# Context attention: first-pass scores of an even and an odd head in two 64-row tiles at once

**Trace summary.** One profiled execution on the slowest core, in us unless ns is written; L12 is line 12 of the kernel. 1 busy time (PEld: TensorE's weight loads), 2 busy tenths in 40 slices (PEclk: granted clock), 3 DMA queues, 4 the chain that ended last, 5 costly groups with the idle time before them and its releaser, 6 DMA issues. The chain is left out here.

```text
span 2531.6 us, 25699 instructions
## 1 busy us (share of the span) xinstructions
PE 1878.7 (74%) x8310; PEld 1099.7 (43%) x8310; DVE 1196.3 (47%) x3710; ACT 703.9 (28%) x1052; POOL 469.1 (19%) x587
## 2 busy tenths in 40 slices
PE   6888888889988669755966596619999943333994
PEld 3232333233345325523542354217888842222773
DVE  4668778866645455545555554630101135552011
ACT  2465555555610131123112211302222210000220
POOL 3322322231000120022003101233112011112302
PEclk8999999999989678867977797759999975555997
DMA  5542232223021401150105021306565521112442
GB/s 157 62 61 39 39 45 33 39 39 52 1 61 57 52 15 58 31 53 28 56 22 51 28 69 23 37 14 218 179 199 190 172 69 34 34 33 82 151 132 77
DMA packets 175092, 176.64 MB, mean 70 GB/s; under 512 B 24038, under 2 KB 163179, under 8 KB 174959
## 3 DMA queue, kind: packets, MB, share of 16 engines
q1 hardware_dynamic: 163087, 157.37, 27.6%
q0 software_dynamic: 9440, 15.28, 2.3%
q10 hardware_dynamic: 2432, 2.36, 0.3%
HBM read 120.68 MB, written 15.07 MB: 54 GB/s over the span
## 5 line engine op out<-in xcount | busy, mean ns | idle before, releaser
L1892 DVE TENSOR_REDUCE ctxat_mx<-banks 128x1 f32<-128x512 f32 x512 | 335.1, 687 | 143.5 <-PE banks L1640 141.1
L1810 ACT ACTIVATE ctxat_probs<-banks 128x1024 f32<-128x1024 f32 x256 | 260.8, 1024 | 176.8 <-PE banks L1661 155.5
L1094 PE MATMUL banks<-mx_w,mx_hidden 128*128 128x256 f32 (+1 forms) x1120 | 251.2, 382 | 4.0 <-ACT mx_hidden L1107 1.2
L1082 PE MATMUL banks<-mx_xt,mx_w 128*128 128x256 f32 (+1 forms) x992 | 239.4, 400 | 9.1 <-DMA mx_b<-in_m_b 9.1
L1107 ACT ACTIVATE mx_hidden<-banks,mx_b 128x256 f32<-128x256 f32 (+1 forms) x248 | 121.0, 488 | 442.7 <-PE banks L1082 442.7
L1640 PE MATMUL banks<-ctxat_ks,ctxat_qs 99*128 99x512 bf16 x512 | 192.3, 393 | 60.1 <-DVE ctxat_mx L1892 57.0
L1094 PEld LDWEIGHTS banks<-mx_w,mx_hidden 128*128 128x128 f32 (+1 forms) x1120 | 202.8, 184 | 46.1 <-ACT mx_hidden L1107 10.1
L121 PE MATMUL banks<-ident,n 128*128 128x128 f32 x160 | 39.4, 428 | 237.9 <-DVE n L112 237.9
L1082 PEld LDWEIGHTS banks<-mx_xt,mx_w 128*128 128x128 f32 x992 | 191.4, 194 | 52.3 <-issue 14.4
L1661 PE MATMUL banks<-ctxat_qs,ctxat_ks 101*128 101x512 bf16 x512 | 156.0, 386 | 0.9 <-ACT ctxat_probs L1810 0.7
L1640 PEld LDWEIGHTS banks<-ctxat_ks,ctxat_qs 99*128 99x128 bf16 x512 | 49.7, 97 | 246.0 <-DVE ctxat_mx L1892 186.7
(11 more groups left out here) (424 smaller groups left out, 2866.4 us busy)
## 6 DMA issues: line engine op xcount, KB each, us to landing
mx_w<-in_m_w SPq DMA_DIRECT2D x62, 1024.0 KB, 7.0
ctxat_ks<-ctxat_kp SPq DMA_DIRECT2D x96, 128.0 KB
ctxat_qs<-ctxat_qp SPq DMA_DIRECT2D x96, 128.0 KB, 5.7
results<-mx_res SPq DMA_DIRECT2D x62, 128.0 KB, 1.7
cmix_wg<-in_gate_w SPq DMA_DIRECT2D x60, 128.0 KB, 2.2
cmix_wu<-in_up_w SPq DMA_DIRECT2D x60, 128.0 KB, 2.4
cmix_wd<-in_down_w SPq DMA_DIRECT2D x60, 128.0 KB, 2.4
at_ks<-at_kp SPq DMA_DIRECT2D x48, 128.0 KB, 5.4
```

Of the source, the lines that this page charges most:

```text
L1082: ins = nc.tensor.matmul(m.ps[:, 2 + n % 4, 0:rows], k["w1"][:, i % 2, c, f * P:(f + 1) * P], k["xt"][:, i % 2, c, :], start=(c == 0), sto ...
L1094: ins = nc.tensor.matmul(m.ps[0:tiles[t], 6 + u % 2, 0:D], k["hidden"][:, i % 2, f, starts[t]:starts[t] + tiles[t]], k["w2"][:, i % 2, f, ...
L1810: nc.scalar.activation(k["probs"][:, u % 4, :, :], m.ps[:, at:at + 2, :], ACT.Exp)\
L1892: v.tensor_reduce(k["mx"][:, g % 2, n // HG % NT, n % HG:n % HG + 1], m.ps[:, u % 2, :], AX_X, ALU.max)\
```

**Old kernel.**

| | before |
|---|---|
| median of the timed runs | 2526.1 us (2525.57 to 2527.06) |
| profiled execution, its own time | 2533.14 us |
| span of the profile | 2531.6 us |
| busy: TensorE, VectorE, ScalarE, GpSimd | 1878.7, 1196.3, 703.9, 469.1 us |
| first and last start of a second-pass exponential | 90.7 and 698.6 us |

**Computes.**

```python
scores = jnp.einsum('bhqd,bhkd->bhqk', q, k)
scores = scores * tau[:, :, None, None] + delta[:, None, None, :]
scores = scores / jnp.sqrt(jnp.asarray(DK, scores.dtype))
p_attn = jax.nn.softmax(scores, axis=-1)
x = jnp.einsum('bhqk,bhkd->bhqd', p_attn, v)
...
return x @ Wo.T + bo
```

**Modification.** The 96 rows are laid out anew, by the parity of the head. Three of the six products ("near") and the delta rows stand in rows 0 to 50 for even heads and 64 to 114 for odd heads; the three others stand in the other half. The first pass uses the near rows alone, one matmul for an even head on rows 0 to 50 and one for an odd head on rows 64 to 114, into two neighbouring banks, and VectorE reduces both banks in one instruction; four banks serve it. The second pass contracts over both halves with the gap between them, which is cleared once in the constant stage, and takes one bank a head, two in all, with one exponential a bank. The copies of rows are twice as many, each of half the partitions of the source. The Newton steps of the normalisation and the split of the maxima go from VectorE to GpSimd, and the evictions of v and of the turned output from ScalarE to VectorE.

```diff
+NEAR, REST = ((0, 0), (0, 1), (1, 0)), ((0, 2), (1, 1), (2, 0))
+NEAR_ROWS = DK * len(NEAR) + 3
...
+            for rows in (m.qs, m.ks):
+                for at in (HP, 3 * HP):
+                    v.memset(rows[at:at + HP], 0.0)
...
-    BANK_M, BANK_O, BANK_P = 2, 3, 4
-    HALF = H // DC
-    RH = 3
+    BANK_P, BANK_O, BANK_M = 4, 6, 7
+    HALF, RH = H // DC, 3
+    SLOTS = 8
...
-            for n in range(8):
-                order.put(at - 118 + 2.5 * n + 0.5, "root1", j, n)
-            order.put(at - 98, "lift", j)
-            order.put(at - 97, "gain", j)
+            order.put(at - 117, "root1", j)
...
+        for u in range(UNITS // 2):
+            order.put(at + 2 * u, "max", j, u)
         for g in range(NG):
             order.put(at + HG * NT * (g + 1) - 0.9, "split_max", j, g)
-            order.put(at + HG * NT * (g + 1) + 2.1, "turn", j, g)
+            order.put(at + HG * NT * (g + 1) + 2.9, "turn", j, g)
             order.put(at + LAG + 7 + 16 * g + 13.3, "select", j, g)
-        for s in range(PAIRS_OF):
-            order.put(at + LAG + 2 * s + 0.1, "score", j, s)
+        for s in range(UNITS):
+            order.put(at + LAG + s + 0.1, "score", j, s)
...
-            for dst, src in ((k["qs"][ROW_DELTA:ROW_MAX], m.quarter_rows), (k["ks"][ROW_MAX:ROWS], m.one_rows)):
-                sp.dma_start(dst.rearrange("i r h s -> i (r h) s"),
-                             src.unsqueeze(1).to_broadcast([dst.shape[0], RH * HALF, S]))\
-                    .then_inc(k["fixed"], 16)
+            for odd in range(2):
+                near = HP * 2 * odd
+                for rows, at, src in ((m.qs, at_delta, m.quarter_rows), (m.ks, at_max, m.one_rows)):
+                    for r in range(RH):
+                        n = src.shape[0]
+                        sp.dma_start(rows[near + at:near + at + n, r, odd],
+                                     src.unsqueeze(1).to_broadcast([n, HALF // 2, S])).then_inc(k["fixed"], 16)
...
+                    for odd in range(2):
+                        at = HP * 2 * odd + at_delta
+                        sp.dma_start(dst[at:at + 3, half(j, c), odd],
+                                     m.delta_rows[:, jobs[j][1], :].unsqueeze(1).to_broadcast([3, HALF // 2, S]))\
+                            .then_inc(rows, 16)
                 for p in range(3):
                     sp.wait_ge(split, 3 * (upto(kind, j, c) - 1) + p + 1)
-                    for r, pair in enumerate(PAIRS):
-                        if pair[side] == p:
-                            sp.dma_start(dst[r * DK:(r + 1) * DK, half(j, c)].rearrange("i h s -> i (h s)"),
-                                         part[:, p]).then_inc(rows, 16)
+                    for odd in range(2):
+                        for pairs, base in ((NEAR, HP * 2 * odd), (REST, HP * 2 * (1 - odd))):
+                            for r, pair in enumerate(pairs):
+                                if pair[side] == p:
+                                    at = base + r * DK
+                                    sp.dma_start(dst[at:at + DK, half(j, c), odd].rearrange("i h s -> i (h s)"),
+                                                 part[P // 2 * odd:P // 2 * (odd + 1), p]).then_inc(rows, 16)
...
-                    nc.tensor.matmul(m.ps[:, u % 2, :], k["qs"][0:ROW_MAX, half(j, c), h % HALF, t * P:(t + 1) * P],
-                                     k["ks"][0:ROW_MAX, half(j, c), h % HALF, :], start=True, stop=True)\
-                        .then_inc(k["scored1"], 1)
+                    for odd in range(2):
+                        near = slice(HP * 2 * odd, HP * 2 * odd + NEAR_ROWS)
+                        ins = nc.tensor.matmul(m.ps[:, 2 * (u % 2) + odd, :],
+                                               m.qs[near, half(j, c), odd, h, t * P:(t + 1) * P],
+                                               m.ks[near, half(j, c), odd, h, :], start=True, stop=True)
+                    ins.then_inc(k["scored1"], 1)
...
-                    for a in range(2):
-                        h = g * HG + i + a
-                        c = h // HALF
-                        ins = nc.tensor.matmul(m.ps[:, BANK_P + 2 * (u % 2) + a, :],
-                                               k["ks"][0:ROWS, half(j, c), h % HALF, t * P:(t + 1) * P],
-                                               k["qs"][0:ROWS, half(j, c), h % HALF, :], start=True, stop=True)
-                    ins.then_inc(k["scored2"], 1)
+                    deep = slice(0, (DK * len(REST) + 64, NEAR_ROWS + 2 + 64)[odd])
+                    nc.tensor.matmul(m.ps[:, BANK_P + u % 2, :], m.ks[deep, half(j, c), odd, h, t * P:(t + 1) * P],
+                                     m.qs[deep, half(j, c), odd, h, :], start=True, stop=True)\
+                        .then_inc(k["scored2"], 1)
...
-                                               k["probs"][:, (2 * u + i // 2) % 4, i % 2, :],
+                                               k["probs"][:, (HG * u + i) % SLOTS, :],
...
-                elif kind == "v":
-                    act.wait_ge(k["vmul"], upto(kind, j, n))
-                    if j >= 2:
-                        act.wait_ge(k["valued"], upto("value", j - 2, NG * NT - 1))
-                    elif j == 0:
-                        act.wait_ge(k["vset"], 1)
-                    nc.scalar.activation(k["v"][:, j % 2, 2 * n:2 * n + 2, :, 0:DK],
-                                         bank.rearrange("p (t h i) -> p t h i", t=2, h=H), ACT.Copy)\
-                        .then_inc(k["vout"], 1)
...
+                    c, h = n // 2, n % 2 * 2
+                    for odd in range(2):
+                        at = HP * 2 * odd + at_max
+                        act.dma_start(m.qs[at:at + 2, half(j, c), odd, h:h + 2, :],
+                                      k["mt"][HG * odd:HG * (odd + 1), u % 2, :]).then_inc(k["mrow"], 16)
...
-                    at = BANK_P + 2 * (u % 2)
-                    nc.scalar.activation(k["probs"][:, u % 4, :, :], m.ps[:, at:at + 2, :], ACT.Exp)\
+                    if u >= SLOTS:
+                        act.wait_ge(k["valued"], u // HG - 1)
+                    nc.scalar.activation(k["probs"][:, u % SLOTS, :], m.ps[:, BANK_P + u % 2, :], ACT.Exp)\
                         .then_inc(k["exped"], 1)
...
-                    nc.scalar.activation(k["on"][:, n, :], bank, ACT.Copy).then_inc(k["back_out"], 1)
...
-            def newton(out, n):
-
-                if n == 0:
-                    link(v.tensor_scalar(k["half"][:], k["var"][:], EPS, None, ALU.add))
-                    link(v.tensor_scalar(k["guess"][:], k["half"][:].bitcast(I32), 1, None, ALU.arith_shift_right))
-                    link(v.tensor_scalar(out.bitcast(I32), k["guess"][:], -1.0, float(0x5F3759DF), ALU.mult, ALU.add))
-                    link(v.tensor_scalar(k["half"][:], k["half"][:], -0.5, None, ALU.mult))
-                else:
-                    link(v.tensor_tensor(k["scr"][:], out, out, ALU.mult))
-                    link(v.tensor_tensor(k["scr"][:], k["scr"][:], k["half"][:], ALU.mult))
-                    link(v.scalar_tensor_tensor(out, k["scr"][:], 1.5, out, ALU.add, ALU.mult))
...
-                    v.tensor_reduce(k["mx"][:, g % 2, n // HG % NT, n % HG:n % HG + 1], m.ps[:, u % 2, :], AX_X,
-                                    ALU.max)\
-                        .then_inc(k["maxed"], 1)
-                elif kind == "split_max":
-                    dve.wait_ge(k["maxed"], upto("max", j, HG * NT * (n + 1) - 1))
-                    u = order.number[(kind, j, n)]
-                    if u:
-                        dve.wait_ge(k["turned"], u)
-                    link(v.tensor_scalar(k["mp"][:, :, 0, :], k["mx"][:, u % 2], -1.0, None, ALU.mult))
-                    v.scalar_tensor_tensor(k["mp"][:, :, 1, :], k["mx"][:, u % 2], -1.0, k["mp"][:, :, 0, :], ALU.mult,
-                                           ALU.subtract).then_inc(k["maxdone"], 1)
+                    v.tensor_reduce(k["mx"][:, g % 2, n // 2 % NT, :, n % 2], m.ps[:, 2 * (u % 2):2 * (u % 2) + 2, :],
+                                    AX_X, ALU.max).then_inc(k["maxed"], 1)
...
+                elif kind == "back":
+                    dve.wait_ge(k["backed"], upto(kind, j, n))
+                    if j:
+                        dve.wait_ge(k["outed"], upto("outp", j - 1, DC - 1))
+                    v.tensor_copy(k["on"][:, n, :], bank).then_inc(k["back_out"], 1)
...
+            def root(out):
+
+                link(g.tensor_scalar(k["half"][:], k["var"][:], EPS, None, ALU.add))
+                link(g.tensor_scalar(out.bitcast(I32), k["half"][:].bitcast(I32), -0.5, float(0x5F3759DF), ALU.mult,
+                                     ALU.add))
+                link(g.tensor_scalar(k["half"][:], k["half"][:], -0.5, None, ALU.mult))
+                for _ in range(3):
+                    link(g.tensor_tensor(k["scr"][:], out, out, ALU.mult))
```

(127 more changed lines are left out.)

46 lines of the change are left out of this document (25 added, 21 removed).

**Effect.** New time over old: 1.0128, so slower.

The changed kernel takes 2557.55 us (median; 2554.97 to 2560.06), against 2526.53 us before: a ratio of 1.0128, 95% interval 1.0115 to 1.0141. It is 31 us slower, outside the range given. The span of the profile went from 2531.6 to 2558.5 us, +26.9 us, and three points of time divide this up. The second-pass exponentials start at 116.8 us instead of 90.7 (+26.1), take 612.0 us from the first start to the last instead of 608.0 (+4.0), and what follows them is 3.2 us shorter.

The account below looks back on a forecast made before the run. No engine was taken as saturated; TensorE's in-order queue was said to set the pace of the exponentials. The phase's -80 us and the start's +30 us sum to -50 us: 2475 us predicted, range 2425 to 2535.

Parts of the forecast that it names:

- 30 us lost at the start: Before the first exponentials: clears on VectorE +19 us and more copies on SyncE +11 us.
- 80 us gained in the phase: Second-pass exponentials, spanning 608 us in eight jobs of 76 us: 10 us less per job expected, -80 us.
- a net relief: VectorE loses half of 512 reduce starts and the Newton steps, gains 32 evictions; no time given.
- the clears: Start, VectorE: clearing 4 x 6144 words takes about 21 us, only 2.09 us falls into a wait: +19 us.
- +11 us for more copies: Start, SyncE: ten more fixed copies and thirteen more row copies before the first maximum, partly hidden, +11 us.
- 256 of the 512 first-pass matmuls vanish from the queue: 54 us: TensorE's queue: if two 64-row tiles overlap, 256 matmuls of about 0.21 us each vanish, 54 us.
- the waits shrinking in proportion: Exponentials' phase: engines' waits shrink along with TensorE's queue, giving 10 us less per job, -80 us in all.
- The rival named in the prediction for a slower outcome: Row tiles don't overlap: 2 us less per job (-16 us), start's 30 us make it 2540 us; slower 0.20.

**Why the prediction was wrong.**

The forecast was 2475 us, 30 us lost at the start and 80 us gained in the phase. The start was nearly right; the phase gained nothing.

**The main cause: a small step on the path went into the queue of an engine that was busy with other things.** The split of the maxima, three instructions of 0.25 us, moved from VectorE to GpSimd. The prediction counted what VectorE loses, the Newton steps of the normalisation among it, as "a net relief"; the split it put at nothing, without a reason, and it did not ask what the receiving queue holds. This is the step that failed first. GpSimd's two Newton roots, which VectorE had done in eight pieces between its maxima, now run in one block of 10.3 us, and the split waits behind them. TensorE, whose queue is in order too, waited 38.3 us for it between 150 and 670 us, four times 8.74 us at once, and behind each of these four its lower clock added about 1.3 us. With the split alone put back on VectorE the kernel took 36 us less (ratio to before 0.9987 instead of 1.0128), and the phase went from 612.0 to 575.5 us. This move alone costs more than the whole slowdown of 31 us. (The reverse, the roots in pieces again with the split left on GpSimd, was not tried.)

**The second cause was foreseen and sized about right: the clears.** The four clears of 6144 words, put ahead of VectorE's work, were forecast at 21 us, +19 us with what falls into a wait. Their rows in the trace hold 20.7 us, as forecast, but 1.3 us of idle precedes each row of 5.18 us: they started 6.49 us apart and occupied 26 us, 1.06 ns a word where short clears had given 0.85. The constant stage ended 22.6 us later. The forecast of +11 us for more copies at the start was too high: from the end of that stage to the first first-pass matmul the time grew by 4.3 us (31.5 to 35.8), and TensorE shows no wait for a copy there; it was late itself, at a granted clock of 0.67 of full speed against 0.78 before. Only with the clears moved away did it wait for the copies, 2.38 us. The first exponential came 26.1 us later against the 30 forecast, so that the sum came out nearly right is in part luck: the clears cost more, the copies less. With the clears moved to where VectorE and GpSimd wait, the kernel took 19 us less, and on top of the split's move 26 us less.

**The third error: the overlap was taken for 54 us.** That two row tiles overlap was right: a pair takes 0.39 us. But each pair now stands between matmuls of another shape, and a change of shape adds 0.10 us between two starts (about the length of a weight load, which then starts only with its matmul), twice a pair, against 0.21 us saved. With both causes away (the split back on VectorE, the clears moved), the first pass over the full height (no overlap, no change of shape) was only 0.36% slower, 9 us (3 to 15), while a pair that shared one 64-row tile (changes of shape, no overlap) was 0.93% slower, 24 us. So the term that was mis-sized is "256 of the 512 first-pass matmuls vanish from the queue: 54 us": net, the row tiles are worth about 9 us. The matmuls' starts in the kernel before, 0.22 and 0.32 us apart, already held this price.

**The pace.** The forecast of -80 us for the phase was 54 us of vanished matmuls and 26 more by "the waits shrinking in proportion". The phase in sum, by the spans of the exponentials in one profiled execution each: the rest of the change without row tiles takes 579.5 us against 608.0 (-28.5), the tiles bring it to 575.4 (-4.1), GpSimd's queue puts 36.5 back, which gives the 612.0 measured. So the two errors, 36.5 us for the queue and about 50 for the tiles, make up the 84 us between forecast and measurement. That 28.5 lies near the 26 does not show that the waits shrank as forecast: between 150 and 670 us TensorE's weight loads' waits for maxima fell from 152.1 to 41.5 us, but waits for exponentials over two single banks, 68.9 us, are new. With both causes away and half of each exponential left out these new waits fell by over a quarter and the time by 19 us, not to the forecast. Two pairs of banks for the second pass cut them from 68.9 to 19.0 us, but the waits for maxima rose from 41.5 to 112.7 us; the phase became 14.4 us shorter, its start came 7.7 us later, and the time fell by 8 us.

The rival named in the prediction for a slower outcome, tiles that don't overlap, was not what happened. The Trainium skill, "TensorEngine Tiling (Array Packing)", section "Key Properties", says that tiles work in parallel and that changing the tiling mode, not just the tile, drains TensorE. This trace agrees with both: 0.39 us for a pair, and 0.32 instead of 0.22 us between starts at each change, with the weight load starting only then.

What stays open: which part of the change, besides the tiles, made the phase 28 us shorter (one reduce for two banks, the Newton steps gone from VectorE, the moved evictions) was not tried one by one. The granted clock may have a share in it, which was not measured apart: between 150 and 670 us it was 0.98 of full speed before and 1.00 with both causes away, with the tiles and without.

**What to carry to other kernels.**

Before a small step is moved to an idle-looking engine, read that engine's queue in order, and look at what stands just ahead of the step; GpSimd's busy share of the span, 19% before and 22% after, says nothing about a block of 10 us at the wrong place. A standstill of TensorE can cost more than its length: here a lower clock added 1.3 us to each 8.74. A clear that is needed only later belongs behind the chain that others wait for. A gain from smaller tiles on TensorE is to be counted with the changes of shape around it: where passes alternate after every pair, two changes took back most of what the overlap saved.

**What the runs showed of the hardware.**

A change of tile shape cost TensorE about 0.10 us (starts 0.32 us apart instead of 0.22 us, 512 columns, bf16), into and out of 64-row tiles as well as before the value matmuls of 32 columns. At a change the weight load of 0.10 us starts together with its matmul; where the shape stays it starts 0.22 us ahead.

Four clears of 32 x 6144 words in a row were recorded at 5.18 us each but started 6.49 us apart, so the row of an instruction can be shorter than what it takes from its queue. By the Trainium skill, "VectorE: DVE Perf Modes", section "Zero memsets can be issued as uint32 (trn2)", a clear of zero can be issued by words of four bytes and takes a cycle an element; the trace shows that form (uint32) and 1.06 ns a word from start to start.

From the start of the attention phase to the first first-pass matmul TensorE's granted clock was 0.67 of full speed (61.5 to 97.3 us) against 0.78 in the kernel before (38.9 to 70.4 us), and the first matmuls for v took 3.78 us against 1.99. Behind a standstill of 8.74 us in the phase it was 0.51 for 3.3 us; behind all four of them eight value matmuls took 1.94 us instead of 1.07.
